# Outlier columns of a down projection quantised in two groups of four batches, with block reciprocals taken a stage earlier

## The edit

The last 128 columns of four batches are taken together by three new groups of steps, each on 512 elements in a partition (`outliers_rounded`, `outliers_left`, `outliers_left_rounded`), and their result overwrites the columns in `H`; a batch only copies its 128 columns from there. The passes over a batch cover the other 1248 columns. The first four batches' outliers come ahead of batch 0, the others' at the ends of the first three turns of the loop, which is written out. The reciprocals of the block maxima are taken in `ffn0_up`, a batch at a time, into `rhb`, and the inverse scales are made from those in one pass with the maximum's bound turned into a minimum. Call sites pass `rhb` along.

```diff
@@ -1211,6 +1211,8 @@
                     dve.wait_ge(S["h_ready"], b + 1)
                     dve.tensor_reduce(hb[:, b], blocks(H[:, b]), AX.X, ALU.max, apply_absolute_value=True)\
                        .then_inc(S["hb_ready"], 1)
+                    dve.wait_ge(S["hb_ready"], b + 1)
+                    dve.reciprocal(rhb[:, b], hb[:, b]).then_inc(S["rhb_ready"], 1)
 
...
@@ -1221,18 +1223,23 @@
                 whole_scale(dve, S, hb, g, psA(0)[:, 0:P])
 
 
-def ffn0_down(nc, sem, ps, ident, w_down, X, stats, mv, H, hb, g, minus):
+def ffn0_down(nc, sem, ps, ident, w_down, X, stats, mv, H, hb, rhb, g, minus):
 
     MT = len(IT)
     with ExitStack() as here:
         sb = sb_in_stack(nc, here)
         W = [sb(f"Wd{s}", [P, MT, D], F32R) for s in "hl"]
-        nsc, inv = sb("d_nsc", [P, B, I0 // BLK]), sb("d_inv", [P, B, I0 // BLK])
+        nsc, inv = hb, rhb
         wT = sb("wdT", [P, KC, I0])
-        V, E, R, A = sb("d_V", [P, 2, I0]), sb("d_E", [P, I0]), sb("d_R", [P, SELECT]), sb("d_A", [P, 2, MT * P])
-
-        E = [E[:], H[:, 0]]
-        bm = sb("d_bm", [P, 3, SELECT // BLK])
+        N = I0 - SELECT
...
@@ -1399,7 +1405,7 @@
                     if isinstance(b, int) and b == 1:
 
                         dve.wait_ge(S["a_ready"], 1)
-                    dve.tensor_tensor(blocks(V[:, u]), blocks(H[:, b]), bcast(inv[:, b], BLK), ALU.mult)\
+                    dve.tensor_tensor(blocks(V[:, u]), blocks(H[:, b, 0:N]), bcast(inv[:, b, 0:N // BLK], BLK), ALU.mult)\
                        .then_inc(S["v_scaled"], 1)
                     dve.wait_ge(S["v_scaled"], b + 1)
...
@@ -1408,15 +1414,14 @@
                 def leave(b, u):
 
                     link = rounding
-                    link.row(b)
-                    v, a, o = V[:, u], A[:, u, 0:I0], slice(N, I0)
+                    v, a = V[:, u], A[:, u]
                     dve.wait_ge(S["steps"], b + 1)
                     if not isinstance(b, int) or b >= 2:
                         dve.wait_ge(S["at_psum"], NP * (b - 1))
                     if isinstance(b, int) and b == B - 1:
 
                         for i, m in enumerate(parts):
-                            c, s = slice(m.start * P, min(m.stop * P, I0)), slice(m.start * P // BLK, min(m.stop * P, I0) // BLK)
+                            c, s = slice(m.start * P, min(m.stop * P, N)), slice(m.start * P // BLK, min(m.stop * P, N) // BLK)
                             dve.scalar_tensor_tensor(v[:, c], E[u][:, c], OFFSET, v[:, c], ALU.add, ALU.add).then_inc(S["part_up"], 1)
                             dve.wait_ge(S["part_up"], i + 1)
                             dve.scalar_tensor_tensor(v[:, c], E[u][:, c], OFFSET, v[:, c], ALU.add, ALU.subtract)\
@@ -1425,28 +1430,54 @@
                             dve.tensor_tensor(blocks(a[:, c]), blocks(v[:, c]), bcast(nsc[:, b, s], BLK), ALU.mult)\
                                .then_inc(S["normal_ready"], 1)
                         dve.wait_ge(S["normal_ready"], b + NP)
-                        link.n += 2
-                        link.base -= 2
                     else:
+                        link.row(b)
                         link(dve.scalar_tensor_tensor(v, E[u], OFFSET, v, ALU.add, ALU.add))
                         link(dve.scalar_tensor_tensor(v, E[u], OFFSET, v, ALU.add, ALU.subtract))
-                        dve.tensor_tensor(blocks(a), blocks(v), bcast(nsc[:, b], BLK), ALU.mult).then_inc(S["normal_ready"], 1)
+                        dve.tensor_tensor(blocks(a[:, 0:N]), blocks(v), bcast(nsc[:, b, 0:N // BLK], BLK), ALU.mult)\
+                           .then_inc(S["normal_ready"], 1)
                         dve.wait_ge(S["normal_ready"], b + 1)
-                    link(dve.scalar_tensor_tensor(R[:], H[:, b, o], g[:, 1:2], a[:, o], ALU.mult, ALU.subtract))
-                    link(dve.tensor_reduce(bm[:, 0], blocks(R[:]), AX.X, ALU.max, apply_absolute_value=True))
+                    dve.tensor_copy(a[:, N:I0], RO[:, b]).then_inc(S["a_ready"], 1)
+
+                outlier = Chain(dve, sem("d_outlier"))
+                by_block = lambda x: x.rearrange("p b (k e) -> p b k e", e=BLK)
+                flat = lambda x: x.rearrange("p b n -> p (b n)")
+
+                def outliers_rounded(half):
+
+                    link, r, c = outlier, slice(half * HALF, (half + 1) * HALF), slice(N // BLK, I0 // BLK)
+                    link(dve.tensor_tensor(by_block(VO[:]), by_block(RO[:, r]), bcast(inv[:, r, c], BLK), ALU.mult))
+                    quantize_fp8(dve, link, flat(VO[:]), flat(EO[:]))
+
+                def outliers_left(half):
+
+                    link, r, c = outlier, slice(half * HALF, (half + 1) * HALF), slice(N // BLK, I0 // BLK)
+                    link(dve.tensor_tensor(by_block(AO[:]), by_block(VO[:]), bcast(nsc[:, r, c], BLK), ALU.mult))
+                    link(dve.scalar_tensor_tensor(RO[:, r], RO[:, r], g[:, 1:2], AO[:], ALU.mult, ALU.add))
+                    link(dve.tensor_reduce(bm[:, 0], by_block(RO[:, r]), AX.X, ALU.max, apply_absolute_value=True))
                     link(dve.tensor_scalar(bm[:, 1], bm[:, 0], 1.0 / FP8_MAX, LEAST, ALU.mult, ALU.max))
                     link(dve.reciprocal(bm[:, 2], bm[:, 1]))
-                    link(dve.tensor_tensor(blocks(v[:, o]), blocks(R[:]), bcast(bm[:, 2], BLK), ALU.mult))
-                    quantize_fp8(dve, link, v[:, o], E[u][:, o])
-                    link(dve.tensor_tensor(blocks(v[:, o]), blocks(v[:, o]), bcast(bm[:, 1], BLK), ALU.mult))
-                    dve.tensor_tensor(a[:, o], a[:, o], v[:, o], ALU.add).then_inc(S["a_ready"], 1)
+
+                def outliers_left_rounded(half):
+
+                    link, r = outlier, slice(half * HALF, (half + 1) * HALF)
+                    link(dve.tensor_tensor(by_block(VO[:]), by_block(RO[:, r]), bcast(bm[:, 2], BLK), ALU.mult))
+                    quantize_fp8(dve, link, flat(VO[:]), flat(EO[:]))
+                    link(dve.tensor_tensor(by_block(VO[:]), by_block(VO[:]), bcast(bm[:, 1], BLK), ALU.mult))
+                    link(dve.tensor_tensor(RO[:, r], VO[:], AO[:], ALU.subtract))
 
                 def body(dve, b, u, more):
                     if more:
                         leave(b + 1, 1 - u)
                     if more >= 2:
                         enter(b + 2, u)
-                    if not isinstance(b, int) or b >= 1:
+                    if b == 0:
+                        outliers_rounded(1)
+                    if b == 1:
+                        outliers_left(1)
+                    if b == 2:
+                        outliers_left_rounded(1)
+                    if b >= 1:
                         add(b - 1, 1 - u)
 
                 def add(b, u):
@@ -1455,18 +1486,19 @@
                     dve.wait_ge(S["x_added"], b + 3)
                     dve.bn_stats(stats[:, b], X[:, b]).then_inc(S["stat_done"], 1)
 
-                scales_link = Chain(dve, sem("d_scales_link"))
-
-                def scales(r):
-                    block_scales(dve, scales_link, hb[:, r], g, nsc[:, r], inv[:, r])
-                    scales_link(dve.tensor_scalar(nsc[:, r], nsc[:, r], -1.0, None, ALU.mult))
-
-                scales(slice(0, 1))
+                link = Chain(dve, sem("d_scales_link"))
+                link(dve.tensor_scalar(most[:], g[:, 1:2], 1.0 / LEAST, None, ALU.mult))
+                link(dve.tensor_scalar(inv[:], rhb[:], FP8_MAX, most[:], ALU.mult, ALU.min))
                 enter(0, 0)
-                scales(slice(1, B))
+                link(dve.tensor_scalar(nsc[:], hb[:], g[:, 1:2], 1.0 / FP8_MAX, ALU.mult, ALU.mult))
+                link(dve.tensor_scalar(nsc[:], nsc[:], LEAST, -1.0, ALU.max, ALU.mult))
+                outliers_rounded(0)
+                outliers_left(0)
+                outliers_left_rounded(0)
                 leave(0, 0)
                 enter(1, 1)
-                rows_loop(body, last=3)(dve)
+                for b in range(B):
+                    body(dve, b, b % 2, B - 1 - b)
                 add(B - 1, (B - 1) % 2)
                 for b in range(B):
                     dve.wait_ge(S["stat_done"], b + 1)
```

More of the change, by code:

```diff
@@ L1114, in block_scales, with ffn0_up @@
     link(dve.tensor_scalar(inv, inv, g[:, 1:2], None, ALU.mult))
-def ffn0_up(nc, sem, ps, ident, W, H, hb, xb, g):
+def ffn0_up(nc, sem, ps, ident, W, H, hb, rhb, xb, g):
     with ExitStack() as here:
@@ L1124, in ffn0_up @@
         T = sb("u_T", [P, I0])
-        names = "max_part max_turned max_whole scale_link a_ready at_psum at_hi at_lo gate_psum up_psum tanh_ready u_ready h_ready hb_ready"
+        names = "max_part max_turned max_whole scale_link a_ready at_psum at_hi at_lo gate_psum up_psum tanh_ready u_ready h_ready hb_ready rhb_ready"
         S = {n: sem("u_" + n) for n in names.split()}
@@ L1229, in ffn0_down @@
         W = [sb(f"Wd{s}", [P, MT, D], F32R) for s in "hl"]
-        nsc, inv = sb("d_nsc", [P, B, I0 // BLK]), sb("d_inv", [P, B, I0 // BLK])
+        nsc, inv = hb, rhb
```

(17 more changed lines are left out.)

## The computation

```python
def _fp8_block_qdq(v):
    vb = v.reshape(*lead, C // BLK, BLK)                  # BLK = 16
    s = jnp.maximum(jnp.max(jnp.abs(vb), axis=-1, keepdims=True) / FP8_MAX, 1e-08)
    q = (vb / s).astype(jnp.float8_e4m3fn).astype(jnp.float32) * s
    ...

def _quant_act(x2d, reorder_index, select_num):           # select_num = 128
    g = jnp.maximum(jnp.max(jnp.abs(x2d)) / GSCALE_DIV, 1e-08)
    xr = (x2d / g)[:, reorder_index]
    n = xr.shape[1] - select_num
    normal = _fp8_block_qdq(xr[:, :n])
    outl = xr[:, n:]
    q1 = _fp8_block_qdq(outl)
    q2 = _fp8_block_qdq(outl - q1)
    A = jnp.concatenate([normal, q1, q2], axis=1)
    return (A, g)

...
h = jax.nn.silu(gate) * up
Am, gm = _quant_act(h, ri_mid, SELECT)
y = Am @ Wd.T * gm
```

## The kernel as it stood

| | |
|---|---|
| time, median of 3 runs | 1352.23 us (1349.5 to 1353.03) |
| profiled execution: time, span | 1350.38 us, 1348.6 us |
| PE busy | 1200.0 us (89%) |
| DVE busy | 997.6 us (74%) |
| ACT busy | 629.2 us (47%) |
| POOL busy | 311.3 us (23%) |
| down stage, from its first VectorE step to its last matmul | 513.86 us to 633.4 us of the span |
| first transposes of a quantised batch on TensorE | from 531.40 us |
| in the stage from 544.0 to 619.5 us (75.5 us) | PE busy 61.69, DVE busy 68.56, ACT busy 26.06 us |

### Its profile

The page is one execution under the profiler, slowest core; times in us unless marked ns, Lnnn a source line. Parts: engine busy times, 40 slices in busy tenths (PEclk is TensorE's granted clock), DMA queues, the critical chain, the costliest instruction groups (busy, mean ns, idle before and its releaser), DMA issues. The chain is left out here.

```text
span 1348.6 us, 20256 instructions
## 1 busy us (share of the span) xinstructions
PE 1200.0 (89%) x7270; PEld 1044.5 (77%) x7270; DVE 997.6 (74%) x1873; ACT 629.2 (47%) x1130; POOL 311.3 (23%) x273
## 2 busy tenths in 40 slices
PE   6799996778779995787799999999999999999858
PEld 6588885566568883665689999999989999999746
DVE  4676774687468868895688787878878787887654
ACT  4577773455301114232556555555545555555311
POOL 2556563765000000000312111111211111120012
PEclk9799999899879998998899999999999999999879
DMA  5000000432000002000211010111101111100001
GB/s 203 1 1 0 0 0 1 141 122 82 1 0 0 0 0 84 1 0 21 86 27 53 13 44 24 40 40 32 48 16 41 30 34 40 32 25 1 1 25 62
DMA packets 21923, 46.31 MB, mean 34 GB/s; under 512 B 2880, under 2 KB 5056, under 8 KB 21840
## 3 DMA queue, kind: packets, MB, share of 16 engines
q1 hardware_dynamic: 19248, 36.75, 8.6%
q0 software_dynamic: 2592, 8.46, 2.2%
HBM read 40.29 MB, written 4.92 MB: 34 GB/s over the span
## 5 line engine op out<-in xcount | busy, mean ns | idle before, releaser
L548 POOL TENSOR_TENSOR PTl<-PT,PTh 128x512 fp32r<-128x512 f32 x64 | 82.1, 1285 | 62.7 <-ACT PTh L476 62.7
L1893 DVE TENSOR_TENSOR QT1l<-T,QT1h 128x512 fp32r<-128x512 f32 x64 | 91.2, 1425 | 1.2 <-ACT QT1h L1801 1.2
L1865 ACT ACTIVATE ATh<-ps 128x512 fp32r<-128x512 f32 x64 | 38.4, 599 | 107.0 <-PE ps L1739 107.0
L1795 ACT ACTIVATE SW<-ps 64x512 f32<-64x512 f32 x128 | 75.8, 593 | 16.9 <-DVE T L1877 14.1
L1843 ACT ACTIVATE E<-ps 128x512 f32<-128x512 f32 x64 | 38.3, 598 | 96.8 <-PE ps L32 96.8
L1612 POOL TENSOR_TENSOR Wi1l<-stage,Wi1h 128x768 fp32r<-128x768 f32 x16 | 30.2, 1889 | 203.1 <-ACT Wi1h L1607 203.1
L30 PE MATMUL ps<-XTh,Wi0h 128*128 128x256 f32 x256 | 75.7, 296 | 0.0
L30 PE MATMUL ps<-XTh,Wi1h 128*128 128x256 f32 x256 | 75.0, 293 | 0.0
L1801 ACT ACTIVATE QT1h<-T 128x512 fp32r<-128x512 f32 x64 | 40.4, 631 | 72.5 <-DVE T L1888 72.5
L30 PE MATMUL ps<-V1h,Ph 128*128 128x130 f32 x256 | 67.9, 265 | 6.7 <-DVE Pl L1981 5.1
L31 PE MATMUL ps<-XTl,Wi0h 128*128 128x256 f32 x256 | 73.0, 285 | 0.0
(11 more groups left out here) (357 smaller groups left out, 4237.4 us busy)
## 6 DMA issues: line engine op xcount, KB each, us to landing
stage<-in_Wqkv SPq DMA_DIRECT2D x30, 384.0 KB, 3.2
stage<-in_Wo SPq DMA_DIRECT2D x28, 256.0 KB, 3.0
ctx_in<-in_ctx SPq DMA_DIRECT2D x8, 256.0 KB, 5.7
X<-in_x SPq DMA_DIRECT2D x1, 2048.0 KB, 11.1
w_down_quantized<-H SPq DMA_DIRECT2D x8, 256.0 KB, 2.1
wdT<-w_down_quantized SPq DMA_DIRECT2D x2, 1024.0 KB, 6.4
out_x<-X SPq DMA_DIRECT2D x8, 256.0 KB, 2.0
wq_in<-in_L_xattn_Wq SPq DMA_DIRECT2D x1, 1024.0 KB, 13.3
```

Of the source, the lines that this page charges most:

```text
L548: pool.tensor_tensor(by_group(PTs[1], g), by_head(PT[:, g % 2]), by_group(PTs[0], g).bitcast(F32), ALU.subtract).then_inc(pt_lo, 1)
L1795: act.activation(SW[to * HF:(to + 1) * HF], psQ(half)[(1 - to) * HF:(2 - to) * HF], ACT.Copy)\
L1865: act.activation(AT[0][:, u], psA.rearrange("p (j n) -> p j n", j=J1), ACT.Copy).then_inc(S["at_hi"], 1)
L1893: dve.tensor_tensor(QT[1][:, at], T[:], QT[0][:, at].bitcast(F32), ALU.subtract)\
```

## Measured

New time over old: 0.9911, so faster.

The changed kernel takes 1339.49 us (median of 5 runs, 1336.7 to 1341.58) against 1352.23 us (1348.06 to 1353.42): a ratio of 0.9911 with a 95% interval of 0.9896 to 0.9927, or 12.7 us by the medians. The two profiled executions have spans of 1348.6 and 1339.8 us. Mean granted clocks of the whole span are 0.949 and 0.946.

What follows compares the result with a forecast made beforehand. VectorE was taken to bound the down stage at 12.40 us a batch, then TensorE; 15 us gained less 2.5 and 3 is 9 to 10 us, so 1343 us, 1338 to 1348 in 8 of 10 cases.

Steps and rivals of the forecast that it cites:

- The sum that gave the size: Down stage: 15 us gained over seven cycles, less 2.5 at the start and 3 for the second group, is 9 to 10 us.
- its time a batch falls to about 8.5 us: VectorE in the down stage: falls by an estimated 3.9 us a batch to about 8.5 us, below TensorE, which becomes the limit.
- TensorE's cycle without the wait: Down stage: TensorE's own work and short latencies take some 10.25 us a batch, without its 2.14 us wait for ScalarE.
- seven cycles shorten by 2.1 us each: Down stage, behind the second group's one-time cost: seven cycles shorten by about 2.1 us, 15 us gained.
- the second group, spread over batches 0 to 2: Down stage: with batch 0's clock and latency costs some 3 us once, as ScalarE waits for a late exponent pass.
- the first group, taken ahead of batch 0: Start of the down stage: a group of sixteen steps on VectorE, about 10.5 us, enters before batch 0.
- batch 0's transposes come 2.5 us later: Start of the down stage: about 2.5 us later than at 531.4 us, 0.7 us of it the last batch's reciprocal.
- the reciprocals fit into VectorE's idle time in the up stage: Up stage: all batches' reciprocals but the last, whose 0.7 us counts, should fit into VectorE's idle time.

## Afterwards

### Why the prediction was right

The main cause of the gain is that the outlier chain no longer stands in each batch's path on VectorE. Before, VectorE needed 12.4 us a batch and TensorE about 10; after, VectorE needs 8.3, and TensorE sets the pace with cycles of 10.0 us. The stage became 10.4 us shorter (125.85 to 115.49 us). With five sums of 512 elements, whose result nobody uses, put on VectorE in the later batches, so that it needed 11.9 us again, cycles of 10.0 and 14.1 us became 11.9 and 18.2 and the stage lost 5.9 us; with two such sums, at 9.8 us a batch, the last cycles stayed at 10.0.

The mechanism was right. The sum that gave the size came near in part by luck, as two of its terms were too small by nearly the same amount.

- That VectorE set the pace, and that its time a batch falls to about 8.5 us: right; 8.3 us. One pass over four batches' outliers took 0.69 us, where four passes of 0.29 us took 1.16. The Trainium skill, page "VectorE: DVE Perf Modes", section "The TRN2 errata", gives (N+151)/0.96 ns for an fp32 `tensor_tensor` addition; an estimate by it is 0.29 us for 128 elements and 0.69 us for 512. By that page, this case's trace agrees.
- That TensorE's cycle without the wait takes 10.25 us: nearly right; 10.0 us.
- That seven cycles shorten by 2.1 us each, 15 us together, before any cost: too small. The seven cycles took 89.8 us before, 12.8 us each and not 12.4, and seven of 10.0 us are 70.1; that is 19.7 us.
- That the second group, spread over batches 0 to 2, costs some 3 us once with batch 0's clock and latency: too small as well, 7.1 us. The way was right: TensorE waited 1.25, 0.71 and 2.38 us for ScalarE, whose rounding steps waited for a late exponent pass of VectorE. But three cycles became 6.7 us longer than 10.0 us each; with that group left out they were 10.0. Batch 0's cycle cost only 0.4 us more than 10.0. That hung on the clock of this execution: 10.4 us at a granted clock of 1.00, where kernels with the same start took 10.4 at 1.00, 11.9 at 0.86 and 11.3 at 0.71.
- The two errors, 4.7 and 4.1 us, nearly cancelled: the seven cycles became 12.6 us shorter, where 15 less 3 is 12.
- That the first group, taken ahead of batch 0, has sixteen steps and costs 10.5 us: the time is right, 10.46 us, but it has seventeen steps.
- That batch 0's transposes come 2.5 us later, 0.7 us of it for the last batch's reciprocal and the rest for the first group: right in size, 2.3 us behind the beginning of the stage, and wrong in its parts. TensorE waited only 0.70 us for that group. The split of the weights ahead of it had itself ended later, its last product by 1.4 us. With the reciprocals moved and no group at all, the transposes came 1.3 us later too.
- That the reciprocals fit into VectorE's idle time in the up stage: right. In 77 us at the end of that stage TensorE is busy 77.00 us in both kernels, while VectorE goes from 57.05 to 60.01 us.
- What the prediction did not say: the two parts of the change need each other. With the reciprocals moved alone the stage gained 0.6 us, because VectorE's lead of 4.7 us at batch 0 ended in a wait of 5.63 us for ScalarE, whose queue held batch 1's steps behind batch 0's transposes. With the grouping alone it gained 6.5 us, as the scale work with its 3.92 us reciprocal then stood ahead of the first group and TensorE waited 7.46 us for its first batch, against 0.70 us with both parts.

The sum of 9 to 10 us was near the stage's 10.4. The medians differ by 12.7 us (1352.23 to 1339.49 us), and the 2.3 us beyond are not explained by the stage; their cause stays open. The changed kernel's five runs alone go from 1336.7 to 1341.58 us, so a difference of this size is there without any change.

### What to carry to other kernels

Find the engine whose cycle has no idle time in the stage, and then the cycle that the next engine would have: the gain in each turn stops there. Small chains of many steps on one batch are paid mostly in fixed cost (here a pass over 128 elements took 0.29 us and one over 512 took 0.69), so they are worth joining over several batches, but the joined work has to go somewhere; put it where the pacing engine is busy with something else, and look at whether an in-order queue between them passes the delay on. A saving at the start of a stage is worth little while the next step waits for another engine (0.6 us here), and can become worth far more when other work is put ahead of that step (3.9 us here). And when a sum of several terms comes out near, compare each term: two of them may be wrong in opposite ways.

### What the runs showed of the hardware

- The clock fell behind some waits of TensorE and not behind others. In the changed kernel, a wait of 2.38 us was followed by six weight products at half speed, starts 0.43 us apart instead of 0.23, and that cycle took 14.11 us at a granted clock of 0.88. With the outliers grouped but the scales made at the start of the stage as before, the same turn with the same wait of 2.38 us stayed at 1.00 and took 12.63 us. The lower level, 1.2 instead of 2.4 GHz, cost 1.5 us there. In the kernel before, cycles with waits of 3.53 and 2.43 us stayed at 1.00, one with a wait of 2.14 us did too, and others with 2.14 and 1.82 us fell to 0.88 and 0.87; the length of a wait alone does not tell them apart.
- In the kernel before, such a stretch cost nothing: the cycle of 13.92 us at 0.88 was followed by one of 10.90 us, and the two together are twice VectorE's 12.4 us. There TensorE was not the limit, and its slower clock was made up for. In the changed kernel the cycle of 14.11 us was followed by one of 10.02, TensorE's own pace, and nothing was made up.
- The reciprocal is dear on VectorE: 0.20 us for 8 elements a partition, 0.35 for 32, 0.69 for 86 and 3.92 for 602, about 6.25 ns for each further element, where a pass with two tensors has 1.04 (0.69 us for 512, 1.59 for 1376).
